# Layer-1 experts of a two-layer network: all eight for every token, or the two chosen ones on sorted tiles

**Profiler page.** One profiled execution on the slowest core, in us unless ns is written; L12 is line 12 of the kernel. 1 busy time (PEld: TensorE's weight loads), 2 busy tenths in 40 slices (PEclk: granted clock), 3 DMA queues, 4 the chain that ended last, 5 costly groups with the idle time before them and its releaser, 6 DMA issues.

```text
span 1169.2 us, 21318 instructions
## 1 busy us (share of the span) xinstructions
PE 1018.0 (87%) x6284; PEld 798.0 (68%) x6285; DVE 849.5 (73%) x1410; ACT 660.5 (56%) x1681; POOL 668.4 (57%) x423
## 2 busy tenths in 40 slices
PE   0677778699999999917799999999999999999995
PEld 0344544499999999917566667666667666676664
DVE  6689998666666666668697777977777877778771
ACT  1245555344444444426467767777776777677773
POOL 0276656122222222333078877978778888779784
PEclk9879899899999999955699999999999999999997
DMA  9940000011111111060000000000000000000000
GB/s 250 238 135 25 27 23 23 14 28 37 36 36 34 33 31 34 28 153 10 1 10 1 19 19 18 0 18 18 18 18 18 0 18 18 18 18 0 18 10 18
DMA packets 58942, 42.92 MB, mean 37 GB/s; under 512 B 4872, under 2 KB 52370, under 8 KB 58912
## 3 DMA queue, kind: packets, MB, share of 16 engines
q1 hardware_dynamic: 54560, 34.12, 11.7%
q0 software_dynamic: 4352, 8.43, 2.3%
HBM read 20.97 MB, written 17.90 MB: 33 GB/s over the span
## 4 chain that ended last, share of the span: by engine, by line
PE 55%; issue 12%; POOL 12%; DVE 10%; ACT 4%; SPq 3%; DMA 2%; DVEq 1%; POOLq 0%; ACTq 0%
PE bank L1353 11%; PE bank L1313 11%; PE bank L1324 11%; PE bank L1399 7%; POOL work L489 7%; PE bank L1243 6%; POOL work L503 4%; PE bank L1377 2%; DMA xs<-work 2%; SPq L370 2%; ACT work L667 1%; PE bank L1414 1%; DVE work L918 1%; DVE work L1022 1%; ACT work L641 1%
## 5 line engine op out<-in xcount | busy, mean ns | idle before, releaser
L489 POOL TENSOR_TENSOR work<-work 128x2048 f32<-128x2048 f32 x64 | 260.1, 4064 | 58.0 <-ACT work L688 58.0
L503 POOL TENSOR_TENSOR work<-work 128x512 f32<-128x512 f32 x128 | 169.4, 1323 | 39.9 <-ACT work L667 38.6
L474 POOL DMA_INDIRECT gs<-work x72 | 71.0, 986 | 200.2 <-DVE work L969 196.0
L1243 PEld LDWEIGHTS bank<-l_sb,work 128*128 128x128 f32 x1024 | 134.0, 193 | 54.9 <-issue 54.4
L1039 DVE TENSOR_TENSOR work<-bank,work 128x2048 f32<-128x2048 f32 x64 | 146.2, 2284 | 19.6 <-ACT work L694 19.6
L667 ACT ACTIVATE work<-bank,work 128x128 f32<-128x128 f32 x512 | 145.2, 365 | 24.8 <-PE bank L1243 24.8
L660 ACT ACTIVATE wm<-bank,cols_sb 128x512 f32<-128x512 f32 x128 | 87.9, 687 | 104.6 <-PE bank L1353 101.6
L1043 DVE TENSOR_REDUCE work<-work 128x256 f32<-128x2048 f32 x64 | 145.5, 2273 | 0.0
L1399 PE MATMUL bank<-ident,work 128*128 128x128 f32 x1024 | 125.5, 277 | 21.6 <-POOL work L489 20.4
L1313 PE MATMUL bank<-work 128*128 128x128 f32 x1152 | 141.6, 277 | 0.0
L1324 PE MATMUL bank<-wts,work 128*128 x1152 | 140.3, 276 | 0.0
(11 more groups left out here) (174 smaller groups left out, 1690.2 us busy)
## 6 DMA issues: line engine op xcount, KB each, us to landing
xs<-work SPq DMA_DIRECT2D x8, 580.5 KB, 13.4
work<-xs SPq DMA_DIRECT2D x72, 64.5 KB
x_all<-in_x SPq DMA_DIRECT2D x8, 512.0 KB, 7.3
wts<-gs SPq DMA_DIRECT2D x8, 512.0 KB, 7.3
work<-wts SPq DMA_DIRECT2D x16, 256.0 KB, 2.3
out<-work SPq DMA_DIRECT2D x16, 256.0 KB, 2.3
wts<-in_w1b SPq DMA_DIRECT2D x1, 2322.0 KB, 17.2
l_sb<-in_l SPq DMA_DIRECT2D x3, 512.0 KB
```

The source lines that it names most:

```text
L474: nc.gpsimd.indirect_dma_start(gs, bass.IndirectOffsetOnAxis(xsb[u][:, P:RW].bitcast(i32), 0), gout[u], None, bounds_check=ntok - 1, oob_i ...
L489: nc.gpsimd.tensor_tensor(av[t % 2].rearrange("p (g h d) -> p g h d", g=H, h=H), a_b, v_b, ALU.mult).then_inc(b_av.sem, 1)
L503: nc.gpsimd.tensor_tensor(y[p], y[p], ysc[e % 2], ALU.add).then_inc(b_ya.sem, 1)
L1243: last = mm(dst[:, j * P:(j + 1) * P], src[:, j * P:(j + 1) * P], rhs, start=True, stop=True)
```

**Starting point.**

| what | value |
| --- | --- |
| time, median of 3 runs (lowest to highest) | 1170.49 us (1170.46 to 1171.56) |
| the profiled execution's own time, and its span | 1170.98 us, 1169.2 us |
| busy over the span: PE, DVE, ACT, POOL | 87%, 73%, 56%, 57% |
| 800 to 880 us, in layer 1: PE, DVE, ACT, POOL busy | 76.1, 61.0, 58.1, 66.0 us of 80 |
| TensorE's granted clock in that stretch, and over the span | 1.00, 0.942 |
| last route instruction of layer 1 (L1162) starts | 579.57 us |
| one DMA issue on SP (L390), median | 332 ns |
| one 128x128 float32 multiplication: instructions of the transposing kind (L1399), mean | 277 ns |

**Reference program.**

```python
    def _L1_attn_ref(x, Wqkv, Wproj, bproj):
        ...
        scores = jnp.einsum('bnhd,bngd->bnhg', q, k) / SCALE
        attn = jax.nn.softmax(scores, axis=-1)
        out = jnp.einsum('bnhg,bngd->bnhd', attn, v)
        ...
        return jnp.einsum('bni,mi->bnm', out, Wproj) + bproj

    def _L1_ffn_ref(x, gate_w, gate_b, w1, b1, w2, b2, w3, b3):
        B, S, D, O, E, K = (2, 256, 128, 128, 8, 2)
        probs = jax.nn.softmax(x @ gate_w.T + gate_b, axis=-1)
        _, topi = jax.lax.top_k(probs, K)
        onehot = jax.nn.one_hot(topi, E, dtype=probs.dtype)
        cw = jnp.einsum('bske,bsk->bse', onehot, probs[..., :K])
        out = jnp.zeros(x.shape[:2] + (O,), x.dtype)
        for e in range(E):
            h = jax.nn.relu(x @ w1[e] + b1[e])
            h = jax.nn.relu(h @ w2[e] + b2[e])
            h = h @ w3[e] + b3[e]
            out = out + cw[..., e:e + 1] * h
        return out
    ...
    xn = _layernorm(x, axis=-1)
    s = _L1_attn_ref(xn, L1_attn_Wqkv, L1_attn_Wproj, L1_attn_bproj)
    g = _silu(_L1_ffn_ref(xn, L1_ffn_gate_w, L1_ffn_gate_b, L1_ffn_w1, L1_ffn_b1, L1_ffn_w2, L1_ffn_b2, L1_ffn_w3, L1_ffn_b3))
    x = x + s * g
```

**Change tried.** The experts' part of layer 1 is rebuilt. After the routing, a new `sort_pairs` numbers the 28 pairs of experts and gives every token a place such that tokens of one pair fill tiles of 128. During the first four blocks of attention (`SB`), GpSimd writes the 64 tiles of normalised rows to their places in DRAM (`scatter1`). In the last 12 blocks, eight sorted tiles per block, 96 in all (`NT2`), are loaded back, with the weights of the tile's two experts (`load_experts`), pass the two experts, and are written by GpSimd to the tokens' rows in DRAM (`scatter2`). Rows have eight buffers and weights four. The attention's result is kept in SBUF, and gate, residual and stores follow after the last block (`gate_chunk`).

```diff
+NC2 = E * (E - 1) // 2
+NT2 = 96
+RW2 = P + 3
+WL = 3 * P + 3
+DS = 8
+SB = 4
+QC = NC2 // 4
...
+            def load_rows(k, u):
+
+                sp.dma_start(x2s[u], xs2_v[bass.ds(k, 1)].rearrange("k p r -> (k p) r")).then_inc(d_x[u], 16)
+
+            def load_experts(k, u):
+                for n in range(2):
+                    e = sp.value_load(tab[0:1, bass.ds(k + n * P, 1)], min_val=0, max_val=E - 1)
+                    sp.dma_start(wab[u][:, n, :], wl[bass.ds(e, 1)].rearrange("e d f -> (e d) f")).then_inc(d_w[u], 16)
+
+            def loads(k, m, n4, left=DS):
+
+                if left > 4:
+                    sp.wait_ge(d_o.sem, d_o.at(k, 1))
+                    load_experts(k + 4, m % 4)
+                if left > 7:
+                    sp.wait_ge(d_sc[(m - 1) % 4], n4 * 16)
+                    load_rows(k + 7, (m + 7) % 8)
+
+            for i in range(SB):
+                next_rows(i, i % 2)
+            sp.wait_ge(tab_ready, 1)
+            sp.wait_ge(scat2, 16 * NTILE)
+            for k in range(DS - 1):
+                load_rows(k, k)
+                if k < 4:
+                    load_experts(k, k)
+            load_rows(DS - 1, DS - 1)
...
+            def block2(i, k0, n8, first=False, last=False):
+
+                for m in range(DS):
+                    left = NT2 - k0 - m if last else DS
+                    if not (first and m == 0):
+                        loads(k0 + m, m, n8 * 2 + (m - 1) // 4 + 1, left)
+                    elif left > 4:
+                        sp.wait_ge(d_o.sem, d_o.at(k0, 1))
+                        load_experts(k0 + 4, 0)
+                    if m == 4 and not last:
...
+            for c in range(NX):
+                sp.dma_start(g_all[:, c * CH:(c + 1) * CH, :], g2_v[:, c * CH:(c + 1) * CH, :]).then_inc(g2_in[c], 16)
+            for c in range(NX):
+                sp.wait_ge(c_x.sem, c_x.at(c, 1))
+                sp.dma_start(out_v[:, c * CH:(c + 1) * CH, :], x_all[:, c * CH:(c + 1) * CH, :]).then_inc(out_done, 16)
+            sp.wait_ge(out_done, 16 * NX)
...
+            def scatter1(t):
+                pool.sem_inc(pool_turn, 1)
+                nc.gpsimd.indirect_dma_start(xs2, bass.IndirectOffsetOnAxis(pos2_i[:, t:t + 1], 0), xrow[:, t, :], None).then_inc(scat2, 16)
+
+            def scatter2(k, m):
+                pool.wait_ge(d_y.sem, d_y.at(k, 1))
+                pool.sem_inc(pool_turn, 1)
+                nc.gpsimd.indirect_dma_start(gs2, bass.IndirectOffsetOnAxis(x2s[m % 8][:, P:P + 1].bitcast(i32), 0), y2[m % 4], None,
+                                             bounds_check=ntok - 1, oob_is_err=False).then_inc(d_sc[m % 4], 16)
+
+            def layer1(i, first=False, k=None):
+                for t in range(TB):
+                    if k is None:
+                        for n in range(NTILE // (SB * TB)):
+                            scatter1((i * TB + t) * (NTILE // (SB * TB)) + n)
                     less_maxima(i, t)
-                    add_expert(i, p, 2 * t - 1)
                     weigh_v(i, t, first)
-                    add_expert(i, p, 2 * t)
-                if not first:
-                    add_x(i - 1)
-
-            layer1(0, 0, first=True)
-            with pool.Fori(0, (NB - 2) // 2) as r:
-                layer1(r * 2 + 1, 1)
-                layer1(r * 2 + 2, 0)
-            layer1(NB - 1, 1)
-            add_expert(NB - 1, 1, 7)
...
+            def weigh_first(k, m):
+                act.wait_ge(d_o.sem, d_o.at(k, 1))
+                if isinstance(k, int) and k >= NT2 - 2:
+                    act.wait_ge(d_y.sem, d_y.at(k, -1))
+                av_(ya[m % 2], banks[3 + m % 4][:, P:2 * P], ACT.Copy, scale=x2s[m % 8][:, P + 1:P + 2]).then_inc(d_ya.sem, 1)
+
+            def expert_step(k, m):
+
+                def inside(n):
+                    return not isinstance(k, int) or 0 <= k + n < NT2
+                if inside(-1):
+                    weigh_first(k - 1, m - 1)
+                if inside(0):
+                    relu2(k, m)
+                if inside(1):
+                    relu1(k + 1, m + 1)
+                if inside(2):
+                    copy_T(k + 2, m + 2)
 
...
+            def layer1(i, first=False, last=False, k=None):
+                def expert(m):
+                    if k is not None:
+                        expert_step(k + m, m)
                 copy_kv(i, 1, first)
-                expert_step(i, p, 0, first)
+                expert(0)
                 if not first:
                     spread_rd(i - 1)
-                hidden_step(i, 1)
-                copy_wT(i)
+                expert(1)
                 if not first:
                     copy_rd(i - 1)
-                weigh_expert(i, p, 0)
                 exps(i, 0, first)
-                start_y(i, p, first)
                 copy_kv(i, 2, first)
-                expert_step(i, p, 2)
+                expert(2)
+                expert(3)
+                exps(i, 1, first)
+                copy_kv(i, 3, first)
+                expert(4)
                 if not first:
-                    tanh1(i - 1, 1 - p)
-                exps(i, 1, first)
-                expert_step(i, p, 3)
-                copy_kv(i, 3, first)
-                expert_step(i, p, 4)
+                    copy_s(i - 1)
+                expert(5)
                 exps(i, 2, first)
-                expert_step(i, p, 5)
                 if not last:
                     copy_kv(i + 1, 0, False)
-                    block_weights(i + 1, 1 - p)
-                expert_step(i, p, 6)
+                expert(6)
+                expert(7)
                 exps(i, 3, first)
-                expert_step(i, p, 7, last=last)
...
+            def weigh_second(k, m):
+
+                dve.wait_ge(d_ya.sem, d_ya.at(k, 1))
+                if not (isinstance(k, int) and k < 4):
+                    dve.wait_ge(d_sc[m % 4], (k // 4 if isinstance(k, int) else k4[0] + m // 4) * 16)
+                v.scalar_tensor_tensor(y2[m % 4], banks[3 + m % 4][:, 2 * P:3 * P], x2s[m % 8][:, P + 2:P + 3], ya[m % 2], ALU.mult, ALU.add).then_inc(d_y.sem, 1)
...
+            def gate_chunk(c):
+                c_ = slice(c * CH, (c + 1) * CH)
+                g_c = g_all[:, c_, :].rearrange("p n d -> p (n d)")
+                dve.wait_ge(c_th.sem, c_th.at(c, 1))
+                link(v.scalar_tensor_tensor(g_c, thc[c % 2], 1.0, g_c, ALU.add, ALU.mult))
+                dve.wait_ge(b_se.sem, b_se.at(NB, 0))
+                v.tensor_tensor(g_all[:, c_, :], g_all[:, c_, :], s_all[:, c_, :], ALU.mult).then_inc(c_g.sem, 1)
...
+
+                link(v.tensor_scalar(below[:, :], below[:, :], -1.0, None, ALU.add))
+                v.tensor_tensor(hi, r1_, r2_, ALU.max)
+                link(v.tensor_tensor(lo, r1_, r2_, ALU.min))
+                link(v.scalar_tensor_tensor(pairf, hi, -3.0, hi, ALU.add, ALU.mult))
+                link(v.scalar_tensor_tensor(pairf, pairf, -0.5, lo, ALU.mult, ALU.subtract))
+                wide = [P, NC2, NTILE]
+                c3 = cum2.rearrange("p (c n) -> p c n", n=NTILE)
+                o3 = oh2.rearrange("p (c n) -> p c n", n=NTILE)
+                v.tensor_tensor(o3, pair_no.unsqueeze(2).to_broadcast(wide), pairf.unsqueeze(1).to_broadcast(wide), ALU.is_equal).then_inc(oh2_ready, 1)
+                dve.wait_ge(mask_ready, 1)
+                for n in range(4):
+                    dve.wait_ge(counts2, n + 1)
+                    r = v.tensor_tensor_scan(cum2[:, n * QC * NTILE:(n + 1) * QC * NTILE], mask2, banks[n][:, 0:QC * NTILE], 0.0, ALU.mult, ALU.add)
+                r.then_inc(scans2, 1)
...
+                for n in range(4):
+                    q = slice(n * QC * NTILE, (n + 1) * QC * NTILE)
+                    r = v.tensor_tensor(cum2[:, q], banks[4 + n][:, 0:QC * NTILE], cum2[:, q], ALU.add)
+                link(r)
+                link(v.tensor_tensor(c3, c3, base2.unsqueeze(2).to_broadcast(wide), ALU.add))
+                link(v.tensor_tensor(cum2, cum2, oh2, ALU.mult))
+                link(v.tensor_reduce(posf2, cum2.rearrange("p (c n) -> p n c", n=NTILE), X, ALU.add))
+                v.tensor_copy(pos2_i[:, :], posf2).then_inc(pos2_ready, 1)
+                dve.wait_ge(abT_ready, 1)
+                v.tensor_copy(tab[0:1, :], banks[0][0:1, 0:2 * P]).then_inc(tab_ready, 1)
...
+            def layer1(i, first=False, k=None):
+
+                def expert(n):
+                    if k is not None and not (isinstance(k, int) and k + n < 0):
+                        weigh_second(k + n, n)
 
                 product(i, 0)
                 if not first:
                     denominators(i - 1, 3)
+                expert(-2)
...
+                    denominators(i, t - 1)
+                    expert(2 * t - 2)
+                    scores(i, t)
+                    maxima(i, t)
+                    if t == 1 and not first:
+                        heads_out(i - 1)
+                    less_maxima(i, t)
```

(253 more changed lines are left out.)

280 lines of the change are left out of this document (114 added, 166 removed).

**Effect.** Change in run time: +26.1%.

The kernel after takes 1475.62 us (median of 4 runs, 1473.16 to 1479.52), the kernel before 1170.47 us (4 runs, one more than in the table of the kernel before). The ratio is 1.2608, with a 95% interval from 1.2578 to 1.2638. The profiled execution took 1479.52 us, with a span of 1477.7 us and a mean granted clock of 0.808.

A forecast was written before the change was run, and what follows sets the result against it. TensorE bounds layer 1 before; after, a ring through SP's queue bounds the last 12 blocks and GpSimd the first four. 1170 + 209 - 20 + 8 + 20 + 25 = about 1410 us, 8 in 10 between 1310 and 1480.

The forecast's parts named there:

- A ring closes: Last 12 blocks: weights of tile j wait on SP for the scatter of tile j-6; 53 us per block, +209 in all.
- One turn of the ring: Each quarter of the last 12 blocks: from one `weigh_v` through scatter, weights and exponential to the next, 13.2 us.
- SP's three issues: SP's queue, between the scatter's landing and the weights' loads: three issues, put at 1.0 us per turn.
- The landing of the weights: Weight loads in each turn: two loads of 198 KB, from issue to landing, about 3.5 us.
- The multiplications, relus and copy: Expert step in each turn, after the weights land: two multiplications, two relus and a copy, 1.4 us.
- The 20 us taken off for the last tiles: End of the last 12 blocks: the last tiles' loads no longer wait, some 20 us off the +209.
- The scatter's landing: GpSimd's scatter to DRAM in each turn: 2.3 us to landing.
- The first four blocks: Bound by GpSimd: 16 scatters of 1.05 + 0.23 and 4 x 4.06 make 37 us; +8 in all.
- Sorting: Before the loop: sorting adds an estimated 20 us.
- The gate at the end: After the last block: the gate of all tokens adds about 25 us.
- The other side: Late blocks: early scatters and weights leave the ring open, about 30 us per block, about 1140 us; faster 0.10.
- a further 18 us: Last term of the unclosed-ring sum for the whole kernel, 1170 - 65 + 53 - 18 = about 1140 us.

**Why the prediction was right, and where its sizes were off.**

The forecast was 1410 us, 8 in 10 between 1310 and 1480, slower with a chance of 0.88. It came to 1475.62 us, near the top of that range. All four groups of terms came out dearer than forecast and none made up for another: the twelve blocks +231.9 us for +189 (+209 less 20), the first four +14.5 for +8, the sort +25.5 for +20, the gate +36.6 for +25, together +308.5 for +242 between the two spans. The mechanism was right; that the time still fell inside the range, by 4 us, is partly luck.

1. **A ring closes: right, and the main cause; it lies behind the 231.9 us of the twelve blocks.** The prediction said that the weights of a tile are asked for behind SP's wait for an earlier scatter, that this scatter follows a `weigh_v`, and that the next `weigh_v` waits through an exponential for the relu on those weights. In the trace a turn took 14.09 us, and the twelve blocks with sorted tiles 647.6 us instead of 415.7. With the rows' loads asked for two tiles later on SP, so that the weights stood behind the scatter eight tiles back and no longer six, the kernel took 1220.3 us instead of 1475.62; with the scatters issued ahead of `weigh_v` and SP unchanged, 1219.3 us. With 1.12 us more put between scatter and weights, a turn grew by 1.22 us and the span by 53.4 us (one run).

2. **One turn of the ring (exponential, `weigh_v`, scatter, SP's loads, weights, first hidden multiplication, relu) was put at 13.2 us and took 14.2: mis-sized by parts that offset each other.** This is the term furthest off in us. SP's three issues, one of rows and two of weights, were put at 1.0 us. The way from the row load's start to the second weight load's start took 2.42 us (1015.12 to 1017.54), since each expert number is first read from a table in SBUF; with each of these reads done twice, SP needed 1.12 us more for the two. The landing of the weights was put at 3.5 us and took 2.43. The multiplications, relus and copy were put at 1.4 us and took 1.92 (1020.09 to 1022.01): TensorE had been idle for 6.40 us, its granted clock was 0.50 in the following 2 us, the 1.2 GHz level, and the first four instructions took 1.22 us together, where four took 0.61 at a granted clock of 0.95 (at 1010.52 us). SP's part and TensorE's cost more than the landing gave back, and over some 45 turns 1 us makes about 45 us, about what the twelve blocks lost beyond the forecast (43 us). The 20 us taken off for the last tiles, whose loads wait no more, came near: the last two quarters took 6.99 and 6.52 us, 15 us less than two turns.

   The scatter's landing, put at 2.3 us, took 2.28. The Trainium skill, "DMA: Bandwidth & Descriptors", section "Anatomy of one DMA", gives a DMA a fixed cost of about 2.0 us plus its bytes at 436 GB/s; this trace agrees, with 2.28 us for the 64 KB scatter and 2.43 us for 193.5 KB of weights, although the page's fit is for DMAs issued by GpSimd and the weights were issued by SP. Two such landings, 4.71 us together, stand in every turn of this ring, where nothing hides them.

3. **The first four blocks: the pace was right, the switch was left out.** Put at +8 us for 16 scatters per block beside `weigh_v` on GpSimd, 37 us per block (against 35.4 this gives 6 us for four blocks, not 8), they took +14.5 us. The pace was 37.3 us per block ((726.50 - 614.60)/3 between first `weigh_v`), just as forecast. The other 6.5 us lie in the switch to the sorted tiles: rows and weights of the first tiles are loaded only when all 64 scatters have landed, and the next `weigh_v` came 16.7 us after the last one (753.60 to 770.31), not about 10. The timeline after, at that place:

```profile
756.77 0.48 PE L1456 MATMUL bank<-ident,work 128*128 128x128 f32 x1 [4.43 <-DMA work<-xs]
...
760.40 1.23 PE L1462 MATMUL bank<-work 128*128 128x128 f32 x4 [3.15 <-DMA work<-in_wl]
...
770.31 4.05 POOL L552 TENSOR_TENSOR work<-work 128x2048 f32<-128x2048 f32 x1 [12.09 <-ACT work L766]
```

4. **Sorting: put at 20 us, an estimate with no measurement behind it; 25.5 measured** up to the first `weigh_v`.

5. **The gate at the end: put at 25 us, likewise an estimate; 36.6 measured.** The eight pieces ran at 4.4 us each, because GpSimd's addition for one piece and VectorE's two multiplications for the next (L1153, L1155) did not run side by side, as these lines of the timeline after show (start us, us, engine, line, idle before):

```profile
1434.99 1.23 DVE L1155 TENSOR_TENSOR wts<-wts,s_all 128x1024 f32<-128x1024 f32 x1
...
1449.38 1.21 DVE L1153 SCALAR_TENSOR_TENSOR wts<-work,wts 128x1024 f32<-128x1024 f32 x1
1449.54 3.26 POOL L614 TENSOR_TENSOR x_all<-x_all,wts 128x1024 f32<-128x1024 f32 x1 [1.16 <-DVE wts L1155]
...
1450.62 3.25 DVE L1155 TENSOR_TENSOR wts<-wts,s_all 128x1024 f32<-128x1024 f32 x1
...
1467.19 2.34 POOL L614 TENSOR_TENSOR x_all<-x_all,wts 128x1024 f32<-128x1024 f32 x1 [1.16 <-DVE wts L1155]
```

   Alone, L1155 takes 1.23 us and the addition 2.34; here 3.25 and 3.26. The times read as turns taken: the addition began 0.16 us after L1153 and ended 2.21 us after L1153's end, and L1155 began during the addition and ended 1.07 us after its end. The Trainium skill, "GPSIMD Engine Reference", section "Specifications", says that GpSimd's interfaces to SBUF are shared with VectorE and that VectorE's instructions with two inputs in SBUF contend for them. The trace agrees: both multiplications of VectorE, and the addition, have two inputs in SBUF.

6. **The other side: the forecast that without a closed ring the time would be about 1140 us was too good.** The two orders in which one turn no longer set the pace gave 1220 us. With the rows asked for later, the twelve blocks took 389.5 us, 26 less than before and not 65, since the block was 33.3 us, not 30; the other three stretches cost 23.6 + 14.5 + 36.6 = 74.7 us more than before and not 53; and for a further 18 us that the forecast took off it names no source, and the runs show none. These three make up the 80 us. So even with the ring out of the way the change loses 49 us of span: the twelve blocks gave back 26 us, and sorting, scattering and the gate apart from the blocks took 75. What bounds a block at 33.3 us was read from the trace alone: the quarters of a block, from one `weigh_v` to the next, take between 6.5 and 11.8 us, and in the long ones the chain goes from `weigh_v` through `sum_heads` on TensorE and the experts' step behind it to the next exponential. No run tested this.

**What to carry to other kernels.**

When work is moved into queues that run in program order, follow one buffer around once: what releases its load, what stands ahead of that load in its queue, and whether the last user of the buffer in turn waits for it. If the walk comes back to where it started, the sum of the latencies on it is the least that one turn can take, however little each engine is busy (here 14.09 us, with TensorE, the busiest, at 303 of 500 us). What counts then is how much work one turn serves, and a wait for a buffer that is needed late must not stand ahead of a load that is needed early. Moving a wait by two tiles, with no more buffers, was worth 255 us here.

**What the runs showed of the hardware that was not expected.**

- Reading one number from a table in SBUF on SP and issuing the load that depends on it took about 1.2 us (1016.37 to 1017.54 us from one weight load's issue to the next), of which the issue itself was 0.33 us.
- VectorE's subtraction of the maxima, 128x256 elements with two inputs in SBUF, took 0.53 us where GpSimd was nearly done with `weigh_v`, and 3.83 us where it started beside a fresh `weigh_v`, as at 736.04 us. The times read as a wait for the end of `weigh_v`, not as a slower run beside it: all 48 times in the kernel after it ended 0.27 to 0.30 us after the end of the `weigh_v` that it had started beside. Where it started after the end, once with the rows asked for later, it took 0.42 us.

```profile
735.54 4.04 POOL L552 TENSOR_TENSOR work<-work 128x2048 f32<-128x2048 f32 x1
736.04 3.83 DVE L1124 TENSOR_TENSOR work<-work 128x256 f32<-128x256 f32 x1
...
774.11 0.53 DVE L1124 TENSOR_TENSOR work<-work 128x256 f32<-128x256 f32 x1
```

- TensorE's granted clock was 0.79 where it waited in every turn of the ring and 0.96 where only the rows' loads were asked for later, with the same multiplications: the lower clock there was an effect of the waits. In the turn shown it was 1.00 from 1015 to 1017 us, 0.55 from 1017 to 1019 and 0.50, the 1.2 GHz level, from 1019 to 1023, after TensorE's last multiplication had ended at 1013.69 us.
